# A fused attention and feed-forward layer: maxima of the weights fetched later, x's first tiles loaded in two pieces, v products placed earlier

## The chip, the cores and the metric

The kernel runs on one core of a Trainium2 chip. Its time is the device time of one execution in microseconds (us). The core has five engines with queues of their own: TensorE (PE; its weight loads are shown as PEld), VectorE (DVE), ScalarE (ACT), GpSimd (POOL) and SyncE (SP), which here only issues DMAs. Engines meet only at semaphores; each works through its own queue in the order in which the program was written.

## The reference

```
x   = x + attention(layernorm(x))       # x: 4 x 1024 x 256, f32; 16 heads of 128
x   = x + ffn(layernorm(x))             # hidden size 704
attention: softmax(q k^T / sqrt(128)) v for each head, times w_out
ffn:       quantize(w) = clip(round(w / mean|w|), -1, 1)
           (sigmoid(h w1^T) * (h w2^T)) w3^T, all three weights quantized
```

The inputs are float32, and the kernel splits each float16 operand into a high and a low half and makes three products (high by high, low by high, high by low) in place of one.

## The kernel before

There are 64 heads over the four batch rows (a head here is one head of one batch row), and each has two chunks of 512 query rows. A chunk g passes through these steps: TensorE makes four score tiles (128 queries by 1024 keys, `score_tile`); DVE takes each tile's maximum (`maximum`) and the bias from it; ScalarE makes the exponential and casts it to its high half p_hi; GpSimd subtracts to get the low half p_lo; SP turns both halves with transposing DMAs (`turn_high`, `turn_low`) into pT; TensorE makes the p v products in four parts (`pv_part`), then the product with w_out (`out_unit`); DVE scales the rows and adds them to acc (`row_scales`, `add_out`).

A body is four chunks, r = 0 to 3, that is two heads; there are 32 bodies, some looped and some, the first among them, written out (`bodies`). A chunk is cut into four quarters, i = 0 to 3. The program of each engine lists by hand, quarter by quarter, what it issues. In chunk r the scores are those of the next chunk, the first two p v parts (i = 2, 3) are those of this one, its last two parts follow in the next chunk (i = 0, 1), and beside them TensorE makes a later head's q (r even) or k (r odd) products (`kq_unit`, i = 0 and 1) and v products (`v_unit`, i = 2). These use two banks u_ps0 and u_ps1 in turn with the out products. The first q or k product of a chunk needs a bank that the out products of two chunks ago left, so it waits for `add_out`'s first pair (acc_a).

The weights of a head are scaled by powers of two, for which the maximum over the whole tile is needed. For every second chunk the path is: SP loads w_raw and wo_raw at i = 0 of an even chunk (`raw_load`, `raw_wo`); DVE takes the maxima within each partition (`w_maximum`, lines 1079 and 1081); SP writes them to DRAM as one row (`values_out`, line 332) and reads that row back into all partitions (`values_in`, line 335); DVE reduces it at i = 3 of the odd chunk (`w_scale`, line 1086), with three small steps in between other work; ScalarE, DVE and GpSimd then split the weights. SP's queue holds all these DMAs and the eight transposes of each chunk in one order (line numbers 323 and 327 for high and low transposes).

In the first body SP also loads the feed-forward weights in six parts (`ffn_half`, lines 364 to 371), three at the end of chunk 0 and three at the end of chunk 1. ScalarE sums their magnitudes one by one in quarters 10 to 15 of that body (`magnitude`, line 889), ahead of the exponential of the same quarter.

In the prologue ScalarE's queue loads x in three parts: tiles 0 to 3, tiles 4 to 8, and the rest. DVE takes the statistics of the first four tiles (line 1015), then the maximum of w_raw, then the aggregates (line 1129), then the next tiles; from there a chain of small steps on DVE leads to the first normalised rows, which TensorE turns.

Of the kernel before, what the change touches and what calls it, by code (L numbers as in the profile page):

```python
# [16 lines left out]
KD = D // P  # L17
# [45 lines left out]
def layer(nc, x, w_qkv, w_out, w1t, w2t, w3t, out, rows):  # L63
    ctx = ExitStack()
    with ctx:
# [94 lines left out]

        x_in = [sem("x_in0"), sem("x_in1"), sem("x_in2")]
        ident_zero, ident_set = sem("ident_zero"), sem("ident_set")
# [150 lines left out]
        def _(sp):  # L313
# [68 lines left out]
            def body(it, norms, first=False, pre=False, last=False, end=None):  # L382
                for r in range(BODY):
# [19 lines left out]
                    for i in range(CT):  # L403

                        pvs, tiles = sp.compute_val(g), sp.compute_val(4 * g + 5 + i)
                        sp.wait_ge(ident_set, 1)
                        if not (first and r == 0):
                            sp.wait_ge(pv_hi, pvs)
                        sp.wait_ge(p_hi, tiles)
                        turn_high((r + 1) % 2, i)  # L410
                        sp.wait_ge(ident_set, 1)
                        if not (first and r == 0):
                            sp.wait_ge(pv_done, pvs)
                        sp.wait_ge(p_lo, tiles)
                        turn_low((r + 1) % 2, i)
                        if r == BODY - 1 and i >= 1:
                            for c, tile in norm_tiles(it, norms)[i - 1:i]:
                                turn_rows(it, c, tile)
                        if i == 2 and maxima:
                            sp.wait_ge(ident_set, 1)  # L420
                            sp.wait_ge(w_max, n + 2)
                            if pre and r == 2:
                                sp.wait_ge(sum_in, 16)
                            values_out(rows_of(z, 2), both(W_MAX, z), max_out[z])
                        if i == 3 and maxima:
                            sp.wait_ge(ident_set, 1)
                            sp.wait_ge(max_out[z], 16 * turn)
                            values_in(rows_of(z, 2), 2, max_in[z])
                        if first and r < 2 and i == CT - 1:
                            for j in range(3 * r, 3 * r + 3):  # L430
                                ffn_half(j)
                        if i == 0 and pre and r == 0:
                            sp.wait_ge(sum_out, 16)
                            sp.wait_ge(tile_lo, it)
                            values_in(sums, 3, sum_in, sum_spread)
# [95 lines left out]
        def _(pe):  # L531
# [135 lines left out]
            def body(it, norms, first=False, pre=False, last=False, end=None):  # L667
                for r in range(BODY):
# [21 lines left out]
                    for i in range(CT):  # L690

                        if not (last and r == BODY - 1):
# [3 lines left out]
                            score_tile(((r + 1) // 2) % 2, (r + 1) % 2, i)  # L696

                        if i < 2:
                            if not (first and r == 0):
# [25 lines left out]
                        if i == 1 and has_kq(r, last):  # L725
# [6 lines left out]
                            else:  # L732
                                kq_unit(1, par, 1, x_next, bank_b(r))
                        if i == 2 and has_v(r, last):
                            if has_kq(r, last):
                                pe.wait_ge(kq_lo, 2 * g + 7)
                            else:
                                pe.wait_ge(acc_a, g - 1)
                            v_unit(1 - par, r % 2, x_same if r < 2 else x_next, bank_a(r))
                        if i == 3:  # L740
# [52 lines left out]
        def _(act):  # L793
# [45 lines left out]

            act.dma_start(acc_t[:, 0:CT, :], x_v[:, 0:CT, :]).then_inc(x_in[0], 16)  # L840
            act.wait_ge(cst_set, 1)
            nc.scalar.copy(cst[:, 62:63], cst[:, 63:64]).then_inc(table_set, 1)
            act.wait_ge(table_set, 1)
            act.dma_start(acc_t[:, CT:AHEAD, :], x_v[:, CT:AHEAD, :]).then_inc(x_in[1], 16)
            act.wait_ge(x_in[1], 16)
            act.dma_start(acc_t[:, AHEAD:TILES, :], x_v[:, AHEAD:TILES, :]).then_inc(x_in[2], 16)
            act.wait_ge(first_scaled, 1)
# [130 lines left out]
        def _(dve):  # L978
# [143 lines left out]

            dve.wait_ge(x_in[0], 16)
            for c in range(CT):
                last = tile_stats(c, c)
            step(last)
            w_maximum(0, 16 * KD, wo=False).then_inc(first_max, 1)
            for c in range(CT):
                nc.vector.bn_aggr(mv[:, c, :], stats[:, c, :])
            dve.wait_ge(x_in[1], 16)  # L1130
            dve.wait_ge(ident_set, 1)
# [144 lines left out]
            def body(it, norms, first=False, pre=False, last=False, end=None):  # L1276
# [3 lines left out]
                def norm_step(m):  # L1280
# [3 lines left out]
                    if m == 0:  # L1284
                        if first:
                            dve.wait_ge(x_in[2], 16)
                        else:
                            dve.wait_ge(tile_out, rows_by(it, norms))
# [24 lines left out]
                for r in range(BODY):  # L1313
# [3 lines left out]
                    for i in range(CT):  # L1317
# [24 lines left out]
                        if i == 3 and has_v(r, last):  # L1342
                            dve.wait_ge(v_hi, g + 3)
                            v_low(1 - par, r % 2, bank_a(r))
                        if scaling:
                            w_scale(scaled, None, 2, scales)
# [22 lines left out]
                        if scaling:  # L1369
                            w_scale(scaled, None, 3, scales)  # L1370
                        if i == 2 and r % 2 == 0 and not (last and r == 2):
                            w_maximum(1 - r // 2, 16 * (KD + (KD + 1) * (it + 1 + r // 2))).then_inc(w_max, 1)
                        if m >= 0:
# [116 lines left out]
```

## Time and profile before

| quantity | value |
|---|---|
| median of 3 runs | 2146.33 us (2145.4 to 2146.87) |
| the profiled execution, its own time | 2145.78 us |
| its span in the profile | 2143.6 us |
| busy: PE, DVE, ACT, POOL | 2120.4, 1764.7, 1619.1, 1163.6 us |
| granted TensorE clock, mean | 0.999 of full |
| packets of SP's DMA queue | 80.2% of the span of 16 DMA engines |

How to read it: the span is what the profiler saw between first and last instruction; the execution's own time is 2.2 us longer. Busy time is summed over the whole span. Whether an engine's work or idle time counts is seen in the chain of waits and in the idle time that stands in brackets behind a row of the timeline, with what ended it.

### The profile page before, as it was taken

To read this page: it belongs to the slowest core of one execution; us is meant where nothing else is said; L and a number is where in the kernel's file an instruction comes from. 1 tells how busy PE (TensorE), PEld (TensorE's weight loads), DVE (VectorE), ACT (ScalarE), POOL (GpSimd) and SP (SyncE) were. 2 spreads that over 40 slices of the span, in tenths; PEclk is the share of its full clock that TensorE was granted. 3 is DMA by queue.
4 is the path that set the end of the run, shared out by engine and by line. 5 is a ranking of instruction groups with operands and counts; after the bars stand their busy time and mean duration, and the time that the engine had idled before them with its cause. 6 is when DMAs were issued, how large, how long until landed. Compare 5 with 4: busy or idle time off the path is not lost.

```text
span 2143.6 us, 46393 instructions
## 1 busy us (share of the span) xinstructions
PE 2120.4 (99%) x13016; PEld 1145.5 (53%) x13016; DVE 1764.7 (82%) x4086; ACT 1619.1 (76%) x2346; POOL 1163.6 (54%) x619
## 2 busy tenths in 40 slices
PE   7999999999999999999999999999999999999999
PEld 4455555555555555555555555555555555555555
DVE  7688778878888888888888888888888888888876
ACT  6777777777777777777777777777777777777644
POOL 3555555555555565555556555565555555555400
PEclk9999999999999999999999999999999999999999
DMA  7998888888998888888888888888988889898621
GB/s 177 188 162 159 157 157 158 162 154 158 161 161 158 158 163 156 161 161 162 157 162 161 155 162 160 164 156 156 167 152 160 159 160 158 158 164 157 123 60 39
DMA packets 1201900, 330.09 MB, mean 154 GB/s; under 512 B 1125232, under 2 KB 1201328, under 8 KB 1201840
## 3 DMA queue, kind: packets, MB, share of 16 engines
q1 hardware_dynamic: 1197696, 325.16, 80.2%
q10 hardware_dynamic: 4144, 4.19, 0.6%
q8 instruction: 30, 0.49, 0.1%
q14 instruction: 30, 0.25, 0.1%
HBM read 49.28 MB, written 4.26 MB: 25 GB/s over the span
## 4 chain that ended last, share of the span: by engine, by line
PE 95%; DVE 2%; SPq 1%; DMA 1%; ACT 1%; issue 0%; POOL 0%; DVEq 0%; ACTq 0%; POOLq 0%
PE o_ps L601 30%; PE s_ps L585 30%; PE u_ps L563 15%; PE u_ps L575 8%; PE u_ps L613 4%; PE o_ps L613 4%; PE s_ps L660 3%; PE o_ps L782 1%; PE u_ps L782 1%; SPq L327 0%; DVE stage L1424 0%; DVE mx L1221 0%; ACT prob L815 0%; DMA wo_raw<-w_out 0%; DMA w_raw<-w_qkv 0%
## 5 line engine op out<-in xcount | busy, mean ns | idle before, releaser
L502 POOL TENSOR_TENSOR p_hl<-prob,p_hl 128x1024 f16<-128x1024 f32 x512 | 1090.8, 2131 | 838.2 <-ACT p_hl L824 838.2
L815 ACT ACTIVATE prob<-s_ps,nbias,cst 128x1024 f32<-128x1024 f32 x512 | 616.1, 1203 | 397.2 <-DVE nbias L1223 395.6
L1221 DVE TENSOR_REDUCE mx<-s_ps 128x1 f32<-128x1024 f32 x512 | 625.9, 1222 | 275.9 <-PE s_ps L585 269.6
L601 PE MATMUL o_ps<-pT,v 128*128 128x512 f16 x3072 | 746.2, 379 | 2.9 <-DMA pT<-p_hl 2.9
L585 PE MATMUL s_ps<-kT,qT 128*128 128x512 f16 x3072 | 746.8, 379 | 0.1
L824 ACT CAST p_hl<-prob 128x1024 f16<-128x1024 f32 x512 | 535.1, 1045 | 44.8 <-ACT prob L815 1.3
L601 PEld LDWEIGHTS o_ps<-pT,v 128*128 128x128 f16 x3072 | 300.1, 98 | 366.0 <-issue 4.5
L585 PEld LDWEIGHTS s_ps<-kT,qT 128*128 128x128 f16 x3072 | 295.0, 98 | 306.5 <-issue 0.7
L563 PE MATMUL u_ps<-xnT,w_hl 128*128 (+1 forms) x1518 | 370.3, 380 | 3.1 <-DVE acc L1248 3.1
L563 PEld LDWEIGHTS u_ps<-xnT,w_hl 128*128 128x128 f16 x1518 | 148.5, 98 | 183.1 <-issue 4.6
L575 PEld LDWEIGHTS u_ps<-w_hl,xnT 128*128 (+1 forms) x3048 | 180.8, 98 | 29.7
L575 PE MATMUL u_ps<-w_hl,xnT 128*128 128x128 f16 x3048 | 190.9, 219 | 0.0
L1223 DVE TENSOR_SCALAR nbias<-mx,cst 128x1 f32<-128x1 f32 x512 | 109.6, 214 | 18.1
L1248 DVE SCALAR_TENSOR_TENSOR acc<-u_ps,rlm,acc 128x256 f32 (+1 forms) x256 | 111.6, 477 | 15.4 <-DVE rlm L1238 14.0
L1248 DVE SCALAR_TENSOR_TENSOR acc<-o_ps,rlm,acc 128x256 f32 (+1 forms) x256 | 111.6, 477 | 0.0
L613 PE MATMUL u_ps<-wo_hl,o_hl 128*128 128x256 f16 x768 | 104.7, 273 | 0.4 <-issue 0.3
L613 PE MATMUL o_ps<-wo_hl,o_hl 128*128 128x256 f16 x768 | 104.8, 273 | 0.0
L815 ACT ACTIVATION_READ_ACCUMULATOR prob<-s_ps,nbias,cst 128x1 f32 x512 | 97.7, 191 | 0.0
L613 PEld LDWEIGHTS u_ps<-wo_hl,o_hl 128*128 128x128 f16 x768 | 75.0, 98 | 36.9 <-issue 1.3
L1203 DVE SCALAR_TENSOR_TENSOR kT<-u_ps,kT 128x512 f16<-128x512 f32 x127 | 86.9, 684 | 5.1 <-ACT kT L802 0.9
L1145 DVE SCALAR_TENSOR_TENSOR w_hl<-w_raw,cst,w_hl 128x768 f16<-128x768 f32 x63 | 89.9, 1428 | 0.1
L1208 DVE SCALAR_TENSOR_TENSOR v<-u_ps,v 128x512 f16<-128x512 f32 x127 | 86.7, 682 | 2.5 <-ACT v L806 1.3
(121 smaller groups left out, 1570.5 us busy)
## 6 DMA issues: line engine op xcount, KB each, us to landing
w_raw<-w_qkv SPq DMA_DIRECT2D x132, 192.0 KB, 2.8
pT<-p_hl SPq DMA_TRANSPOSE x1024, 3.2
wo_raw<-w_out SPq DMA_DIRECT2D x64, 128.0 KB, 2.7
stage<-rows SPq DMA_DIRECT2D x64, 128.0 KB, 3.9
out<-acc SPq DMA_DIRECT2D x15, 256.0 KB, 2.1
acc<-x ACTq DMA_DIRECT2D x1, 2944.0 KB, 12.1
rows<-cst SPq DMA_DIRECT2D x64, 1.0 KB, 3.3
xnT<-stage SPq DMA_TRANSPOSE x47, 2.5
```

The costliest lines, as they stand in the source:

```text
L502: nc.gpsimd.tensor_tensor(p_hl[:, i, LO, :], prob[:, i, :], p_hl[:, i, HI, :], ALU.subtract).then_inc(p_lo, 1)
L563: last = nc.tensor.matmul(bank[:, :], w_hl[:, par, a, k, which * HD:(which + 1) * HD], xnT[:, b, k, bass.ds(x0 + c * CH, CH)], start=n == ...
L575: last = nc.tensor.matmul(bank[:, j * HD:(j + 1) * HD], xnT[:, b, k, bass.ds(x0 + c * CH + j * P, P)], w_hl[:, par, a, k, 2 * HD:3 * HD], ...
L585: last = nc.tensor.matmul(s_ps[i % 2][:, half * CH:(half + 1) * CH], qT[:, par, a, c * CH + i * P:c * CH + (i + 1) * P], kT[:, par, b, hal ...
L601: mm = nc.tensor.matmul(o_ps[c_par][:, :], v[:, par, a, t * P:(t + 1) * P], pT[:, c_par, b, t, :], start=m == 0, stop=m == len(PV) - 1)
L613: last = nc.tensor.matmul(bank[:, j * D:(j + 1) * D], o_hl[:, a, i * P:(i + 1) * P], wo_hl[:, par, b, :], start=n == 0, stop=n == 2)
L815: nc.scalar.activation(prob[:, i, :], s_ps[i % 2][:, :], ACT.Exp, bias=nbias[:, c:c + 1], scale=col(EXP_SC + head_par), accum_out=rsum[:, ...
L824: nc.scalar.copy(p_hl[:, i, HI, :], prob[:, i, :]).then_inc(p_hi, 1)
L1145: nc.vector.scalar_tensor_tensor(out=w_hl[:, par, LO, :, :], in0=w_raw[:, par, :, :], scalar=col(W_MUL + 2 * par), in1=w_hl[:, par, HI, :, :],
L1221: nc.vector.reduce_max(mx[:, c:c + 1], s_ps[i % 2][:, :], X).then_inc(s_max, 1)
L1223: nc.vector.tensor_scalar(nbias[:, c:c + 1], mx[:, c:c + 1], col(EXP_NSC + head_par), LN_P, ALU.mult, ALU.add).then_inc(s_bias, 1)
L1248: last = nc.vector.scalar_tensor_tensor(out=acc[:, z], in0=bank[:, j * D:(j + 1) * D], scalar=rlm[:, RW * c_mod + t:RW * c_mod + t + 1], i ...
```

## The change

Four moves in the order of the engines' programs, with no operation added except one DMA:

1. x's tiles 0 to 3 are loaded by two DMAs of two tiles each, with a semaphore each, and DVE waits for them in turn. The four aggregates stand ahead of the maximum of w_raw.
2. On DVE, `w_maximum` moves from the end of quarter 2 of an even chunk to quarter 3, behind v's low half and ahead of the row scales.
3. On SP, `values_out` moves from behind the transposes of quarter 2 to between the two transposes of quarter 3, and `values_in` from behind quarter 3 of the even chunk to behind the two transposes of quarter 0 of the odd chunk. The feed-forward weights are loaded at the ends of chunks 0 and 2 in place of 0 and 1.
4. On TensorE, `v_unit` moves in quarter 2 (the third quarter) from behind the first p v part to ahead of it, with its waits.

```diff
--- before.py
+++ after.py
@@ -158,7 +158,7 @@
         u_ps = [pb("u_ps0"), pb("u_ps1")]
 
 
-        x_in = [sem("x_in0"), sem("x_in1"), sem("x_in2")]
+        x_in = [sem(f"x_in{j}") for j in range(4)]
         ident_zero, ident_set = sem("ident_zero"), sem("ident_set")
         cst_set = sem("cst_set")
 
@@ -408,6 +408,12 @@
                             sp.wait_ge(pv_hi, pvs)
                         sp.wait_ge(p_hi, tiles)
                         turn_high((r + 1) % 2, i)
+                        if i == 3 and maxima:
+                            sp.wait_ge(ident_set, 1)
+                            sp.wait_ge(w_max, n + 2)
+                            if pre and r == 2:
+                                sp.wait_ge(sum_in, 16)
+                            values_out(rows_of(z, 2), both(W_MAX, z), max_out[z])
                         sp.wait_ge(ident_set, 1)
                         if not (first and r == 0):
                             sp.wait_ge(pv_done, pvs)
@@ -416,18 +422,12 @@
                         if r == BODY - 1 and i >= 1:
                             for c, tile in norm_tiles(it, norms)[i - 1:i]:
                                 turn_rows(it, c, tile)
-                        if i == 2 and maxima:
-                            sp.wait_ge(ident_set, 1)
-                            sp.wait_ge(w_max, n + 2)
-                            if pre and r == 2:
-                                sp.wait_ge(sum_in, 16)
-                            values_out(rows_of(z, 2), both(W_MAX, z), max_out[z])
-                        if i == 3 and maxima:
+                        if i == 0 and r % 2 == 1:
                             sp.wait_ge(ident_set, 1)
                             sp.wait_ge(max_out[z], 16 * turn)
                             values_in(rows_of(z, 2), 2, max_in[z])
-                        if first and r < 2 and i == CT - 1:
-                            for j in range(3 * r, 3 * r + 3):
+                        if first and r % 2 == 0 and i == CT - 1:
+                            for j in range(3 * (r // 2), 3 * (r // 2) + 3):
                                 ffn_half(j)
                         if i == 0 and pre and r == 0:
                             sp.wait_ge(sum_out, 16)
@@ -695,6 +695,12 @@
                             pe.wait_ge(s_exp, 4 * g + 3 + i)
                             score_tile(((r + 1) // 2) % 2, (r + 1) % 2, i)
 
+                        if i == 2 and has_v(r, last):
+                            if has_kq(r, last):
+                                pe.wait_ge(kq_lo, 2 * g + 7)
+                            else:
+                                pe.wait_ge(acc_a, g - 1)
+                            v_unit(1 - par, r % 2, x_same if r < 2 else x_next, bank_a(r))
                         if i < 2:
                             if not (first and r == 0):
 
@@ -731,12 +737,6 @@
                                 kq_unit(0, 1 - par, 1, x_same if r == 0 else x_next, bank_b(r))
                             else:
                                 kq_unit(1, par, 1, x_next, bank_b(r))
-                        if i == 2 and has_v(r, last):
-                            if has_kq(r, last):
-                                pe.wait_ge(kq_lo, 2 * g + 7)
-                            else:
-                                pe.wait_ge(acc_a, g - 1)
-                            v_unit(1 - par, r % 2, x_same if r < 2 else x_next, bank_a(r))
                         if i == 3:
                             if not (first and r == 0):
                                 if has_kq(r, last):
@@ -837,13 +837,15 @@
                 nc.scalar.activation(wo_hl[:, par, HI, :], wo_raw[:, par, :], ACT.Copy,
                                      scale=col(W_MUL + 2 * par + 1)).then_inc(wo_high, 1)
 
-            act.dma_start(acc_t[:, 0:CT, :], x_v[:, 0:CT, :]).then_inc(x_in[0], 16)
+            for j in range(2):
+                t = slice(CT // 2 * j, CT // 2 * (j + 1))
+                act.dma_start(acc_t[:, t, :], x_v[:, t, :]).then_inc(x_in[j], 16)
             act.wait_ge(cst_set, 1)
             nc.scalar.copy(cst[:, 62:63], cst[:, 63:64]).then_inc(table_set, 1)
             act.wait_ge(table_set, 1)
-            act.dma_start(acc_t[:, CT:AHEAD, :], x_v[:, CT:AHEAD, :]).then_inc(x_in[1], 16)
-            act.wait_ge(x_in[1], 16)
-            act.dma_start(acc_t[:, AHEAD:TILES, :], x_v[:, AHEAD:TILES, :]).then_inc(x_in[2], 16)
+            act.dma_start(acc_t[:, CT:AHEAD, :], x_v[:, CT:AHEAD, :]).then_inc(x_in[2], 16)
+            act.wait_ge(x_in[2], 16)
+            act.dma_start(acc_t[:, AHEAD:TILES, :], x_v[:, AHEAD:TILES, :]).then_inc(x_in[3], 16)
             act.wait_ge(first_scaled, 1)
             split_high(0)
 
@@ -1120,14 +1122,15 @@
                                              2.0 ** -60, 1.0 / W_SCALE, ALU.max, ALU.mult))
                 nc.vector.reciprocal(cst[:, both(W_MUL, par)], cst[:, both(W_INV, par)]).then_inc(first_scaled, 1)
 
-            dve.wait_ge(x_in[0], 16)
             for c in range(CT):
+                if c % 2 == 0:
+                    dve.wait_ge(x_in[c // 2], 16)
                 last = tile_stats(c, c)
             step(last)
-            w_maximum(0, 16 * KD, wo=False).then_inc(first_max, 1)
             for c in range(CT):
                 nc.vector.bn_aggr(mv[:, c, :], stats[:, c, :])
-            dve.wait_ge(x_in[1], 16)
+            w_maximum(0, 16 * KD, wo=False).then_inc(first_max, 1)
+            dve.wait_ge(x_in[2], 16)
             dve.wait_ge(ident_set, 1)
             for c in range(CT, CT + 2):
                 tile_stats(c, c)
@@ -1283,7 +1286,7 @@
                         dve.wait_ge(tile_step, TILE_STEPS * it + min(m, TILE_STEPS))
                     if m == 0:
                         if first:
-                            dve.wait_ge(x_in[2], 16)
+                            dve.wait_ge(x_in[3], 16)
                         else:
                             dve.wait_ge(tile_out, rows_by(it, norms))
                         if norms[1]:
@@ -1342,6 +1345,8 @@
                         if i == 3 and has_v(r, last):
                             dve.wait_ge(v_hi, g + 3)
                             v_low(1 - par, r % 2, bank_a(r))
+                        if i == 3 and r % 2 == 0 and not (last and r == 2):
+                            w_maximum(1 - r // 2, 16 * (KD + (KD + 1) * (it + 1 + r // 2))).then_inc(w_max, 1)
                         if scaling:
                             w_scale(scaled, None, 2, scales)
                         if m >= 0:
@@ -1368,8 +1373,6 @@
                             row_scales(r, g, par, begins=first and r == 0)
                         if scaling:
                             w_scale(scaled, None, 3, scales)
-                        if i == 2 and r % 2 == 0 and not (last and r == 2):
-                            w_maximum(1 - r // 2, 16 * (KD + (KD + 1) * (it + 1 + r // 2))).then_inc(w_max, 1)
                         if m >= 0:
                             norm_step(m + 2)
                         at = CT * r + i
```

## Rows read from the trace of the kernel before

**Rows 1.** The page, part 1: busy us, share of the span, instructions by engine.
```profile
PE 2120.4 (99%) x13016; PEld 1145.5 (53%) x13016; DVE 1764.7 (82%) x4086; ACT 1619.1 (76%) x2346; POOL 1163.6 (54%) x619
```

**Rows 2.** List of waits of TensorE: total us, times, longest.
```profile
PE o_ps L601 <- DMA pT<-p_hl: 2.9, 3, 1.2
```

**Rows 3.** Timeline of TensorE: start, us, engine, line, operation, idle before and releaser.
```profile
42.58 1.46 PE L601 MATMUL o_ps<-pT,v 128*128 128x512 f16 x6 [0.64 <-DMA pT<-p_hl]
...
58.22 1.46 PE L601 MATMUL o_ps<-pT,v 128*128 128x512 f16 x6 [1.19 <-DMA pT<-p_hl]
...
67.35 1.46 PE L563 MATMUL u_ps<-xnT,w_hl 128*128 128x512 f16 x6
...
75.02 1.46 PE L601 MATMUL o_ps<-pT,v 128*128 128x512 f16 x6 [1.04 <-DMA pT<-p_hl]
...
87.38 2.74 PE L563 MATMUL u_ps<-xnT,w_hl 128*128 128x512 f16 x6 [3.08 <-DVE acc L1248]
```

**Rows 4.** Windows: stretch, length, busy (PE, PEld, DVE, ACT, POOL), clock, DMA share, GB/s.
```profile
87.38:88.70 1.32, 1.32 (x4) 0.50 (x5) 1.28 (x3) 1.32 (x2) 0.43 (x1) 0.50 0.98 187
```

**Rows 5.** Timeline of ScalarE's queue in the prologue.
```profile
7.77 0.39 ACTq L846 DMA_DIRECT2D acc<-x  x1
```

**Rows 6.** Timeline of VectorE (DVE), first body.
```profile
42.04 0.68 DVE L1203 SCALAR_TENSOR_TENSOR qT<-u_ps,qT 128x512 f16<-128x512 f32 x1
...
63.74 0.41 DVE L1086 TENSOR_REDUCE cst<-stage 128x2 f32<-128x256 f32 x1
...
65.97 0.74 DVE L1248 SCALAR_TENSOR_TENSOR acc<-u_ps,rlm,acc 128x256 f32<-128x256 f32 x2
...
82.94 0.42 DVE L1079 TENSOR_REDUCE cst<-wo_raw 128x1 f32<-128x256 f32 x1 [6.25 <-DMA wo_raw<-w_out]
```

**Rows 7.** Timeline of SyncE's queue, first body.
```profile
54.29 0.53 SPq L332 DMA_DIRECT2D rows<-cst  x1
...
58.20 0.91 SPq L364 DMA_DIRECT2D stage<-w1t  x2
...
62.26 3.75 SPq L327 DMA_TRANSPOSE pT<-p_hl  x1
...
74.29 0.57 SPq L364 DMA_DIRECT2D stage<-w2t  x1
...
81.34 1.40 SPq L327 DMA_TRANSPOSE pT<-p_hl  x1
```

**Rows 8.** DMA issues from 57.7, from 74.2, whole span: KB each, us to landing.
```profile
stage<-rows SPq DMA_DIRECT2D x1, 128.0 KB, 5.7
...
stage<-w2t SPq DMA_DIRECT2D x1, 352.0 KB, 3.7
...
stage<-rows SPq DMA_DIRECT2D x64, 128.0 KB, 3.9
```

**Rows 9.** Timeline of ScalarE, chunk 3.
```profile
91.62 0.78 ACT L889 ACTIVATE stage<-stage 128x704 f16<-128x704 f32 x1
```

**Rows 10.** Timeline of all engines, two chunks amid the loop.
```profile
1018.81 0.94 DVE L1081 TENSOR_REDUCE cst<-w_raw 128x1 f32<-128x768 f32 x1
...
1022.36 0.88 DVE L1248 SCALAR_TENSOR_TENSOR acc<-u_ps,rlm,acc 128x256 f32 x2
...
1024.10 2.13 POOL L502 TENSOR_TENSOR p_hl<-prob,p_hl 128x1024 f16<-128x1024 f32 x1 [2.06 <-ACT p_hl L824]
...
1024.59 1.18 PEld L563 LDWEIGHTS u_ps<-xnT,w_hl 128*128 128x128 f16 x6
...
1029.93 1.46 SPq L327 DMA_TRANSPOSE pT<-p_hl  x1
...
1036.79 0.41 DVE L1086 TENSOR_REDUCE cst<-stage 128x2 f32<-128x256 f32 x1
```

**Rows 11.** Timeline of VectorE and GpSimd (POOL), last body.
```profile
2013.85 2.13 POOL L502 TENSOR_TENSOR p_hl<-prob,p_hl 128x1024 f16<-128x1024 f32 x1 [0.68 <-ACT p_hl L824]
...
2014.75 1.25 DVE L1238 TENSOR_SCALAR rlm<-rl,cst 128x5 f32<-128x5 f32 x1
```

## The prediction

> **What bounds the kernel now.** The page's first part comes first: TensorE is busy 99% of the span [rows 1], so outside its own idle time there is nothing to win, and each new idle stretch costs its full length. The list of TensorE's waits comes next. Three waits for transposes of p make 2.9 us together [rows 2], and the timeline places these and one more: 0.64, 1.19 and 1.04 us at 42.58, 58.22 and 75.02, each ahead of the first p v products of a chunk, and 3.08 us ahead of a q product at 87.38 [rows 3]. All four lie in the first body. The last costs more than it lasts: in the 1.3 us from 87.38 on the granted clock is 0.50, the lower level of 1.2 GHz [rows 4], and those six products take 2.74 us where the same six took 1.46 at 67.35 [rows 3]. That is 1.3 us more. From 100 us to the end of attention no wait of TensorE is left, so the moves inside the loop can't speed it up; they can only spoil it. What can go is 0.6 + 1.2 + 1.0 + 3.1 + 1.3 = 7.2 us, and a little in the prologue.
>
> **The change part by part.**
>
> **x in two pieces, bn_aggr ahead of the weight maximum.** The aggregates move into DVE's wait for w_raw. Behind the maximum, DVE next needs x tiles 4 to 8, and these land no sooner than now: ScalarE, which waits for the same semaphore, issues its third load at 7.77 [rows 5], just when DVE now begins these tiles. So nothing is won. One more issue on ScalarE's queue (0.39 us, same row) goes ahead of that load; the DMA engines are full then, so I take +0.1 us, between -0.1 (late start hidden, a little won) and +0.4 (the whole issue).
>
> **v products ahead of the first p v products.** They fill 1.34 us in front of a wait for a transpose. In the first chunk they have a wait of their own: the q half before them must have left the bank, and DVE does that from 42.04 to 42.72 [rows 6], later than the transpose lands (42.58). So +0.2 there. At 58.22 the wait is 1.19 us, less than the v products, and the k half that they need is out by then: -1.2. From there on nothing waits at this place anyway. In the loop v starts 1.3 us sooner; no wait of TensorE stands there now, and the half before it has left the bank by the end of the score tile.
>
> **The feed-forward loads.** Three stay at the end of chunk 0, three move from the end of chunk 1 to the end of chunk 2, behind the weight loads of chunk 2. Today these weight loads queue behind them, and DVE sits 6.25 us at 82.94 for wo_raw [rows 6]; this delays acc and gives the 3.08 us at 87.38. That goes, and so does the 1.04 at 75.02 (its transposes are no longer late relative to TensorE): -1.0 - 3.1 - 1.3 = -5.4.
>
> **The maxima a quarter later.** The write of the maxima moves behind the last high transpose, and the read back moves from ahead of the first loads to behind them and behind two transposes of chunk 1. This is what I expect to be late next. In the queue of the kernel before: the write at 54.29, two transposes, the read, loads from 58.20, second transpose of the next chunk at 62.26, done at 66.01 [rows 7]. Without the read in front, the loads start at 57.6. From the first load to the end of the second transpose it was 7.8 us in this group and, with the second one (74.29 to 82.74), 8.45 us with three weight issues (2.3 us) in between [rows 7]. I take 6.5, between 4.1 (issue times alone) and 7.8. So the read is issued at 64.1. It took 5.7 us in this place and 3.9 as the median [rows 8]: 4.5 gives 68.6, with 65.6 and 71.1 as ends. DVE, in order, wants it in the last quarter of chunk 1, where it stood at 63.74 [rows 6] and, with TensorE 1.0 sooner, would stand at 62.7. Queued behind the wait are v's low half, the row scales and both additions to acc; from this read to the end of the first pair it was 63.74 to 66.71, 3.0 us [rows 6]. So acc is ready at 71.6. The q product at 67.35 waits for it, which would be at 66.35: 5.25 us, and as this is more than 3.08, the low clock again, 1.3. Together +6.55, between +3.6 and +9.1.
>
> The second group of loads now ends chunk 2. By the same steps it is issued at about 92. ScalarE takes the magnitude of the fourth piece at 91.62 [rows 9], now before it lands: the first load of that group needed 3.7 us [rows 8], so 95.7. That is 4.1 us later than it starts now, at a time when TensorE is where it was before (+6.55 and -5.4 make +0.1 by then, with the terms ahead). Behind that wait on ScalarE stand the rest of its work for chunk 3 and, at the end, v's high half, for which DVE's row scales wait; ScalarE idles a quarter of the time and makes up about half. The second read of maxima, 92 + 6.5 + 4.5 = 103, comes some 2 us after DVE's turn as well. I take +2.0, between 0 (both hidden) and +4.1.
>
> **In the loop**, 62 times. The weight maximum costs DVE 0.42 [rows 6] plus 0.94 [rows 10] less overlap, 1.2 us. It used to fill DVE's wait for the last score tile; now it stands ahead of the row scales. The addition to acc ended at 1023.24 and the weight load that needs it started at 1024.59 [rows 10]: 1.35 us in the chunks with the normalised rows, 1.5 in the others, some 30 of each. So 0.15 to 0.3 us is left, and the cost is nothing, by the smallest of margins. If the margin is gone, each tenth of a microsecond counts 62 times. The read of the maxima, a quarter later, is issued behind the low transpose at 1029.93; with POOL 0.6 us later that is 1031.9. DVE wants it at 1036.79 [rows 10]: 4.9 us, against a median landing of 3.9 [rows 8]. Three places where the queue lags 2 us will wait: +0.5, between 0 and +3. Ternary steps in the last bodies leave one smaller margin: +0.3.
>
> Sum: 0.1 + 0.2 - 1.2 - 5.4 + 6.55 + 2.0 + 0.5 + 0.3 = +3.05 us. The profiled execution took 2145.78 us (span 2143.6 and 2.2 around it), 0.55 below the median of 2146.33. So 2148.8 by its own time, 2149.3 beside the median.
>
> **The rivals.** Changes of up to 0.2% (4.3 us) can't be told from none.
>
> 1. *The new waits are short.* The read lands at 65.6, the clock stays up and the second group hides: 0.3 - 1.2 - 5.4 + 2.3 + 0.5 = -3.5, or 2142.8; at the very best, -5. For it: the silence in the DMA queue after 58.20 may have been the read's own. Against it: the read can't overtake loads in its queue. Chance 0.15, a third of it over 0.2%.
>
> 2. *The margin on acc is gone (the other side).* Place: the first k product of every second chunk. It decides as soon as row scales and addition end over 1.35 us later than now. 0.15 us each, 62 times, is +9: 2158. For it: the margin is one tenth of the maximum's cost. Against it: both durations are constant in the trace. Chance 0.15.
>
> 3. *The read comes later still,* at 71.1 and likewise in chunk 3: +2.5 and +2, so 2154. For it: 5.7 us and 3.75 us in this very place [rows 7, 8]. Against: the second group went faster. Chance 0.15.
>
> 4. *DVE's row scale meets GpSimd.* Once, at 2014.75, that tiny operation took 1.25 us and ended with a GpSimd subtraction that ran from 2013.85 for 2.13 us [rows 11]; it ends otherwise before GpSimd begins. In the loop it moves from 1022.15 to 1023.35, and GpSimd begins at 1024.10 [rows 10]: 0.5 us of room. Were it missed, one microsecond of DVE, less the margin, would be lost 62 times: +50, 2200. Chance 0.05. The Trainium skill ("SBUF — State Buffer", "Who interferes with whom") says that DVE and GpSimd take turns on a shared port as an exclusive lock, the later one waiting for the whole instruction, and that tensor_reduce is exempt on this chip; by that rule the maximum itself may stand anywhere, but what it pushes may not. The row at 2014.75 agrees.
>
> **How the numbers follow.** My forecast has 0.50: one wait takes the place of another, 2149.3, from 2147 to 2152 in itself. Over all cases: faster 0.07 (a third of rival 1, and what I don't see), same 0.53 (most of the forecast, the rest of 1), slower 0.40 (rivals 2 to 4 and the upper end of the forecast). The range 2142.8 to 2156.0 takes in rivals 1 and 3 and the lower edge of 2.
>
> **What would show it.** In the list of waits, 6.25 us for wo_raw gone, and instead DVE waiting some 5 us for stage<-rows near 68 us, and ScalarE near 95 us for a feed-forward load. TensorE: no wait at 58 and 75, one of about 5 us near 71 with granted clock 0.5 behind it, one or two of about 1 us near 101 to 106, none after 110. Wrong: if the read near 65 us lands before DVE comes to it, or if TensorE shows waits for acc all along the loop.

## The result: 2161.0 us, slower by 0.7%, and the profile after

The changed kernel takes 2161.01 us (median of 4 runs, 2160.18 to 2162.11), the kernel before in the same comparison 2145.86. The ratio is 1.0073, with a 95% interval of 1.0061 to 1.0085. The forecast of 2149.3 and its range up to 2156.0 were both too low. The profiled execution took 2160.18 us, with a span of 2158.3.

The page's first part (busy us, share, count) against [rows 1], and TensorE's waits against [rows 2] (total us, times, longest):

```profile
PE 2128.0 (99%) x13016; PEld 1147.3 (53%) x13016; DVE 1758.2 (81%) x4086; ACT 1619.3 (75%) x2346; POOL 1160.4 (54%) x619
```

```profile
PE u_ps L563 <- DVE acc L1251: 6.3, 2, 4.9
...
PE o_ps L601 <- issue: 3.2, 15, 0.2
```

The waits for transposes are gone, one of 4.9 us for acc is there, and fifteen small ones that end with "issue". To find the 14.7 us, both traces are cut at the same instructions (the first turned rows; the product with w_out in the third chunk of the second body and in the last body):

| stretch | predicted | profile after against before |
|---|---|---|
| prologue, to the first turned rows | +0.1 | +0.70 |
| first body and what follows it, to 150 us | +2.15 | +2.56 |
| loop, up to the last body, 1865 us | +0.5 | +11.24 |
| ending | +0.3 | +0.15 |

The first body went nearly as forecast. TensorE's timeline after (start, us, engine, line, operation, idle before and what ended it; the lines have moved by 2 or 3):

```profile
42.99 1.51 PE L575 MATMUL u_ps<-w_hl,xnT 128*128 128x128 f16 x24 [0.75 <-DVE qT L1206]
71.48 2.74 PE L563 MATMUL u_ps<-xnT,w_hl 128*128 128x512 f16 x6 [4.90 <-DVE acc L1251]
99.14 1.47 PE L585 MATMUL s_ps<-kT,qT 128*128 128x512 f16 x6 [0.82 <-ACT prob L815]
...
107.60 1.47 PE L563 MATMUL u_ps<-xnT,w_hl 128*128 128x512 f16 x6 [1.41 <-DVE acc L1251]
```

Against [rows 3] the waits at 58, 75 and 87 us are gone, and one of 4.90 us at 71.48 has come. The chain that leads to it, on SP, VectorE and, for the second group of loads, ScalarE:

```profile
58.03 1.05 SPq L364 DMA_DIRECT2D stage<-w1t  x2
...
61.01 4.12 SPq L327 DMA_TRANSPOSE pT<-p_hl  x1
65.22 0.53 SPq L335 DMA_DIRECT2D stage<-rows  x1
```

```profile
68.45 0.42 DVE L1088 TENSOR_REDUCE cst<-stage 128x2 f32<-128x256 f32 x1 [5.56 <-DMA stage<-rows]
```

```profile
97.01 0.79 ACT L891 ACTIVATE stage<-stage 128x704 f16<-128x704 f32 x1 [4.18 <-DMA stage<-w2t]
```

The read of the maxima is issued at 65.22, behind the loads and a transpose that sat 4.12 us, and VectorE gets it at 68.45; the forecast had 64.1 and 68.6. Two misses cancel here: the read is issued 1.1 us later than forecast, and it is there 3.2 us after its issue in place of 4.5. Behind the wait the clock is at its lower level for longer than the 1.3 us of [rows 4]; windows of TensorE (stretch, length, busy and count, granted clock, DMA share, GB/s):

```profile
71.48:75.70 4.22, 4.22 (x11) 0.53 1.28 182
75.70:78.00 2.30, 2.30 (x13) 1.00 0.78 129
```

That is 4.22 x 0.47 = 2.0 us. What was not forecast is the loop. One chunk of it in the changed kernel, TensorE first, then VectorE:

```profile
1006.51 1.46 PE L585 MATMUL s_ps<-kT,qT 128*128 128x512 f16 x6
1007.80 1.75 PE L575 MATMUL u_ps<-w_hl,xnT 128*128 128x128 f16 x24
1009.76 1.46 PE L601 MATMUL o_ps<-pT,v 128*128 128x512 f16 x6 [0.21 <-issue]
```

```profile
1006.62 0.69 DVE L1206 SCALAR_TENSOR_TENSOR kT<-u_ps,kT 128x512 f16<-128x512 f32 x1
```

The 24 v products take 1.75 us, where 1.50 is usual, and the p v products start 1.96 us after them in place of 1.34. Their idle time is put down to "issue": no wait is open. The granted clock is 1.00. In all, chunk 1 takes 16.22 to 16.24 us in bodies 9 to 22 and 16.36 in body 8, where the others take 15.60; in bodies 23 to 27 it takes 15.85 to 15.88. 14 x 0.63 + 0.76 + 5 x 0.27 = 10.9 us: nearly the whole of the loop's loss.

### The profile page after: what moved, and what is told of

Same layout as the page of the kernel before. It is cut to its first block, busy times and chain, and to the rows that moved or that the text cites. A ratio compares the mean times of both kernels' runs of the same rounds, so it can differ in the third digit from the quotient of the medians.

```text
span 2158.3 us, 46393 instructions
## 1 busy us (share of the span) xinstructions
PE 2128.0 (99%) x13016; PEld 1147.3 (53%) x13016; DVE 1758.2 (81%) x4086; ACT 1619.3 (75%) x2346; POOL 1160.4 (54%) x619
## 4 chain that ended last, share of the span: by engine, by line
PE 93%; DVE 2%; ACT 1%; SPq 1%; issue 1%; DMA 1%; POOL 0%; ACTq 0%; DVEq 0%; POOLq 0%
PE o_ps L601 29%; PE s_ps L585 29%; PE u_ps L563 15%; PE u_ps L575 8%; PE u_ps L613 4%; PE o_ps L613 4%; PE s_ps L660 3%; PE o_ps L782 1%; PE u_ps L782 1%; SPq L327 1%; ACT prob L815 1%; DVE mx L1224 0%; SPq L323 0%; DVE acc L1251 0%; DVE stage L1427 0%
## 5 line engine op out<-in xcount | busy, mean ns | idle before, releaser
L585 PEld LDWEIGHTS s_ps<-kT,qT 128*128 128x128 f16 x3072 | 300.4, 98 | 338.3 <-ACT prob L815 2.8
L601 PEld LDWEIGHTS o_ps<-pT,v 128*128 128x128 f16 x3072 | 294.7, 98 | 338.5 <-issue 6.1
```

What stands on the lines that cost most here:

```text
L585: last = nc.tensor.matmul(s_ps[i % 2][:, half * CH:(half + 1) * CH], qT[:, par, a, c * CH + i * P:c * CH + (i + 1) * P], kT[:, par, b, hal ...
L601: mm = nc.tensor.matmul(o_ps[c_par][:, :], v[:, par, a, t * P:(t + 1) * P], pT[:, c_par, b, t, :], start=m == 0, stop=m == len(PV) - 1)
```

## The experiments

Theory A, as it stood at first: the v products wait for the low half of k (VectorE, line 1206) to leave their bank. In the kernel before, it left 1.79 us ahead of them: VectorE ends at 999.58, the products start at 1001.37.

```profile
998.89 0.69 DVE L1203 SCALAR_TENSOR_TENSOR kT<-u_ps,kT 128x512 f16<-128x512 f32 x1
```

```profile
1001.37 1.50 PE L575 MATMUL u_ps<-w_hl,xnT 128*128 128x128 f16 x24
```

Moved ahead of 1.29 us of products, they have a lead of 0.49 (1006.62 + 0.69 to 1007.80), and with so short a lead TensorE's queue, which stood at the wait, does not get ahead of products that take 56 ns each. Rival B: the loss comes from somewhere else in the change, the maxima above all. "Lead" below is this distance from VectorE's end to the first v product.

**The v products alone.** The kernel before, with the block of `v_unit` moved as in the change and nothing else:

```diff
+                        if i == 2 and has_v(r, last):
+                            ...
+                            v_unit(1 - par, r % 2, x_same if r < 2 else x_next, bank_a(r))
                         if i < 2:
```

> The kernel before with one part of the change: the v products ahead of the first p v part. Theory A (the loop's loss comes from this move alone: the wait of the v products for the q or k half's low part is released too shortly before them, so TensorE's queue is not filled ahead of their 48 short instructions): 0.62 us more in each of the 15 bodies that normalise two tiles and 0.27 in each of the 5 that follow, 10.8 in all, less 1.0 in the first body: 2155.7 (2154.5 to 2157). Rival B (it comes from the maxima, whose place on DVE uses up the margin on acc): no loss in the loop, 2144.9 (2144 to 2146.5).

2155.6 us (2154.11 to 2156.55), ratio 1.0047 (1.0030 to 1.0063). Chunk 1 shows the same 16.22 and 15.85. The move alone makes the loss; B falls.

**All but the v products.** The changed kernel, this block put back.

> The changed kernel with the v products back behind the first p v part. Theory A: every chunk of the loop takes 15.60 us, the first body keeps its wait of about 5 us near 71 us and the prologue its 0.7: 2150 (2149 to 2151.5). Rival B: the loop keeps its loss, 2160 to 2162.

2150.71 us (2148.13 to 2154.72), ratio 1.0028 (1.0018 to 1.0038), every chunk of the loop 15.60. The rest of the change costs some 5 us. In the profiled execution, whose span is 2.6 us longer than that of the kernel before, the first body has 2.3 of it.

**The lead given back.** The changed kernel; in chunk 1 VectorE takes k's low half ahead of the statistics of the rows (0.75 us):

```diff
-                        if m >= 0:
+                        late = r == 1 and i == 1
+                        if m >= 0 and not late:
                             norm_step(m)
...
+                        if m >= 0 and late:
+                            norm_step(m)
+                            out_scale(1 - par, 0)
...
-                            if i == 1:
+                            if i == 1 and not late:
                                 out_scale(1 - par, 0)
```

> The changed kernel, v products still ahead, but on DVE in the second quarter of chunk 1 the k half's low part is taken ahead of the statistics of the rows in place of behind them. Nothing changes on TensorE. Theory A: the lead of that release over the v products grows from 0.49 us to over 1.1, the 0.62 and 0.27 go, 2150 (2149 to 2151.5). Rival B, and a rival C (the v products at this place are slow for a reason of their own, as the register work in front of them): 2160 to 2162.

2150.74 us (2150.18 to 2154.11), the lead 1.61 us, every chunk of the loop 15.60, with the v products still ahead. It is not their place that costs, but their place with this lead.

**The loads of x alone.** The kernel before, with x's first tiles in two pieces and the aggregates ahead of the maximum.

> The kernel before with x's first tiles in two pieces and the aggregates ahead of the weight maximum. If the prologue's 0.70 us is the two loads' (the third load of x is issued 0.5 us later and lands as much later, with a longer landing): TensorE turns the first rows at 14.6 in place of 13.9 and DVE waits over 1 us for x. If it is not: 13.9. The time itself moves too little to tell.

One run, 2145.16 us, first rows turned at 13.92 us (13.89 before). The eight profiled executions with these loads turn them at 13.63 to 14.98, 14.25 in the mean, the seven without at 13.68 to 14.21, 13.98 in the mean. So the +0.70 above is mostly scatter of a landing; the difference of the means, 0.27, lies within the -0.1 to +0.4 forecast and does not stand clear of that scatter.

**The lead taken away elsewhere.** The first kernel of this section, with six small maxima on VectorE, whose results are read by nothing, ahead of k's low half in chunk 3 of bodies 1 to 27; then with three and with four:

```diff
+                        if i == 1 and r == 3 and not first and not last and not pre and end is None:
+                            for x in range(6):
+                                nc.vector.reduce_max(cst[:, 48 + x:49 + x], ident[:, :], X)
```

> The kernel before with the v products ahead (as in the first experiment), and in chunk 3 of the 27 looped bodies six small maxima of a constant tile on DVE ahead of the k half's low part, whose results nothing reads. They shorten the lead of that release over the v products, which is 1.6 us there, to some 0.5 to 0.7. Theory A (the lead decides): chunk 3 of those bodies loses 0.4 to 0.7 us, as chunk 1 does, and the time is 2167 to 2175. Rival C (something of chunk 1 alone): chunk 3 keeps its 15.60 us and the time is 2155.6.

> v products ahead as in e1_v_only, and three small maxima of VectorE (six in e5_late_kq, whose results are read by nothing here either) ahead of the low half of k in chunk 3 of 27 looped bodies. Six cost 1.24 us of VectorE and left 0.45 us between the end of the low half of k and the v products, so one is worth about 0.2 us. Three leave about 1.05 us. Theory A (the loss depends on this lead: 0.62 us at 0.49, 0.27 at 0.88, none at 1.03) expects chunk 3 at 15.60 us as in e1_v_only, so the time of e1_v_only, 2155.6 (2153 to 2158). A rival in which the loss grows in proportion to the work added to VectorE (six brought 13.8 us) expects half of it, 2162.5.

> As e9_three_small with four small maxima, whose results are read by nothing: the lead in chunk 3 is then about 0.85 us. Theory A expects chunk 3 of the 27 bodies at about 15.87 us (the loss of 0.27 that a lead of 0.88 had), so 2155.6 + 27 x 0.27 = 2163 (2160 to 2165). The proportional rival expects 2155.6 + 9.2 = 2164.8, and the same time per small maximum as e9_three_small.

2169.41 us with six (2168.61 and 2170.21), 2161.27 with four (2160.05 to 2162.02), 2158.74 with three (2158.19 to 2159.06). The fifth and sixth together cost 8.1 us, the fourth 2.5: not in proportion, as the rival had it. Three were to cost nothing by A, and the time lies above its range. Of the 3.1 us more than with v alone the loop has 1.9 (0.07 to 0.12 in 21 of the chunks, 0.31 in one); in the profiled executions the rest is in the first body, which this edit leaves alone. Over all runs the loss of a chunk by its lead is (the first pass through a loop loses 0.06 to 0.25 us more, for a reason that stays open):

| lead, us | loss, us | lead + 1.34 + loss |
|---|---|---|
| 0.45 | 0.65 | 2.44 |
| 0.49 | 0.62 | 2.45 |
| 0.84 | 0.26 | 2.44 |
| 0.88 | 0.25 to 0.28 | 2.47 to 2.50 |
| 1.03 | 0.07 | 2.44 |
| 1.37 and more | 0 | |

So the p v products can't start until 2.45 us after the release; 1.34 of that is covered by the v products, and the lead has to be 1.11 us. But in some chunks this did not hold. With six maxima, chunk 3 lost 0.65 in bodies 1 to 22, and in bodies 23 to 27, at the same lead, nothing. The timeline of two such chunks, one of each kind:

```profile
1172.34 1.78 PE L575 MATMUL u_ps<-w_hl,xnT 128*128 128x128 f16 x24
1174.34 1.46 PE L601 MATMUL o_ps<-pT,v 128*128 128x512 f16 x6 [0.21 <-issue]
...
1741.95 1.50 PE L575 MATMUL u_ps<-w_hl,xnT 128*128 128x128 f16 x24
1743.29 1.46 PE L601 MATMUL o_ps<-pT,v 128*128 128x512 f16 x6
```

Chunk 1 of body 28 of the changed kernel, too, has a lead of only 0.66 and loses nothing. Lead alone, theory A as it stood, is therefore not the cause. The difference is in line 575: the rows of xnT are found from the batch, `it // 8`. In a loop whose bodies span two batches this is a register; in bodies 23 to 27 chunk 3 works for `(it + 1) // 8`, which is 3 throughout and a constant, as in the bodies that are written out. The trace of the changed kernel shows what the register brings, as rows of line 575 on the queue of the weight loads (PEldq; count, then the minimum, median and maximum in ns):

```profile
L575 PEldq FUSED_REGOPS  x1008: 46/46/51, 144.3 to 1763.7; - x168
L575 PEldq ALU_OP  x336: 32/32/32, 143.8 to 1762.2; - x168
```

These are 84 times 12 and 84 times 4: the chunks of bodies 1 to 27 in which the batch is a register number 14 + 60 + 10 = 84. Each has 12 x 46 + 4 x 32 = 680 ns of register work just ahead of and among its 24 products. The Trainium skill ("Perfetto Trace Analysis", "Sequencer Loop") says that an engine's sequencer reads one instruction after another, pushes those for the engine into a queue and starts control instructions in its own microcode. These rows agree: the register instructions stand in the rows of the queue (PEldq) and not in the engine's busy time. The runs below give the price.

**Without the register instructions, in two ways.** The changed kernel, with the v products of chunk 1 in looped bodies always reading batch 0 (this leaves out the right rows of the other batches); and the changed kernel, with TensorE's loop cut at the batches:

```diff
-                            v_unit(1 - par, r % 2, x_same if r < 2 else x_next, bank_a(r))
+                            fixed = r == 1 and not isinstance(it, int)
+                            v_unit(1 - par, r % 2, 0 if fixed else x_same if r < 2 else x_next, bank_a(r))
```

```diff
+                with engine.Fori(BODIES_B, 2 * BODIES_B) as it:
+                    body(it, norms=(True, True))
+                with engine.Fori(2 * BODIES_B, TILES - AHEAD) as it:
+                    body(it, norms=(True, True))
+                body(TILES - AHEAD, norms=(False, True))
+                with engine.Fori(3 * BODIES_B, BODIES - ENDING) as it:
+                    body(it, norms=(False, True))
```

> The changed kernel, but in chunk 1 of the looped bodies the v products read the rows of batch 0 whatever the batch (this leaves out the right rows of batches 1 to 3). The 16 register instructions that stand among these 24 products are then gone; the order, the waits and the lead of k's low half (0.49 us in bodies 8 to 22, 0.88 in 23 to 27) stay. If it is these instructions that make TensorE's queue slower than the products (2.45 us from the release to the p v products behind, against 1.34 of products), chunk 1 takes 15.60 us everywhere and the time is 2161.0 - 10.8 = 2150.2 (2148.5 to 2152). If the lead alone counts (theory A as it stood), nothing changes: 2161.

> The changed kernel with TensorE's loop over bodies 8 to 27 cut at the batches (8 to 15, 16 to 22, 23 alone, 24 to 27), so that in chunk 1 the batch is a constant and the 16 register instructions are not there; the work and its order are the same. If the register instructions are the cause, 2150.2 (2148.5 to 2152) as for e12_fixed_rows, up to 1 us more if a branch more at each cut costs something. If the lead alone counts, 2161.

2152.05 us (2149.06 to 2152.79) and 2149.61 us (2148.68 to 2151.23), against 2161.01 and 2150.71 without the move of v. The first is just above its range; its profiled execution has a new wait of 2.33 us in the last body, told of below. In both every chunk 1 of the loop is back at 15.60, at the lead that lost 0.62. The cut loop, TensorE and VectorE:

```profile
1003.87 1.50 PE L584 MATMUL u_ps<-w_hl,xnT 128*128 128x128 f16 x24
1005.21 1.46 PE L610 MATMUL o_ps<-pT,v 128*128 128x512 f16 x6
```

```profile
1002.69 0.69 DVE L1215 SCALAR_TENSOR_TENSOR kT<-u_ps,kT 128x512 f16<-128x512 f32 x1
```

```profile
L584 PEldq FUSED_REGOPS  x360: 46/46/51, 144.9 to 1035.5; - x180
```

The lead is 0.49 again, 360 register instructions are left of 1008 (30 chunks of 12), and the p v products follow after 1.34 us. So the loss needs both: rows whose address is in a register, with the register instructions that this brings among short products, and a release less than 1.11 us ahead of them. Both runs take away the register address and its instructions together; what part each has is not shown. The first body, where the address is a constant, shows how short a lead can then be: in the changed kernel VectorE ends 0.06 us ahead of the v products at 42.99, and the p v products follow 1.35 us behind their start, at 44.34.

```profile
42.25 0.68 DVE L1206 SCALAR_TENSOR_TENSOR qT<-u_ps,qT 128x512 f16<-128x512 f32 x1
```

**The first body: the order of SP's queue.** Without the move of v, the first group of feed-forward loads goes behind the read of the maxima (quarter 0 of chunk 1); then the second group too (quarter 0 of chunk 2). The edit of the second, without the lines that put v back:

```diff
-                        if first and r % 2 == 0 and i == CT - 1:
-                            for j in range(3 * (r // 2), 3 * (r // 2) + 3):
+                        if first and r in (1, 2) and i == 0:
+                            for j in range(3 * (r - 1), 3 * (r - 1) + 3):
```

> The changed kernel with the v products back, and the first three feed-forward loads behind the read of the maxima in chunk 1 in place of ahead of it. If the wait of DVE near 68 us comes from the loads ahead of the read: the read lands near 64.5, TensorE's wait falls from about 4 us to 1 or 2 and its clock stays up there; the second group still makes ScalarE wait; 2146.5 (2145 to 2149). If the read is late for another reason: 2150.7.

> As the one before, and the last three feed-forward loads behind the first two transposes of chunk 2 in place of the end of chunk 2. If ScalarE's wait for the fourth load makes TensorE's waits of 1.3 and 1.4 us near 98 and 106 us: these go, 2144.5 (2143 to 2147). If not: as the one before.

2147.88 us (2145.63 to 2148.63), ratio 1.0014 (1.0005 to 1.0023), and 2144.59 (2143.45 to 2145.50), ratio 1.0001 (0.9992 to 1.0011). The wait for acc fell from 3.84 to 2.30 us (1 to 2 was expected, with the clock staying up; it fell to its lower level here too), and the waits at 98 and 106 went with the second group. With both groups moved the time is back at that of the kernel before, so the 5 us of the change without v come from the order of these loads, as the forecast had it. The 2.30 us of the second run do not: VectorE still waits 2.13 us for the read, now issued ahead of the loads, and a row scale behind it takes 1.06 us in place of 0.23 beside a GpSimd subtraction (66.63 and 65.54 us).

**A better kernel?** The kernel before, with the second group in quarter 0 of chunk 2 and v ahead in chunks 1 and 2 of the first body alone; and the same with the six parts one by one:

```diff
-                        if first and r < 2 and i == CT - 1:
+                        if first and (r, i) in ((0, CT - 1), (2, 0)):
...
+                        v_ahead = first and r in (1, 2)
```

```diff
+            FFN_AT = ((0, 3), (1, 0), (1, 1), (1, 2), (1, 3), (2, 2))
...
+                        if first and (r, i) in FFN_AT:
+                            ffn_half(FFN_AT.index((r, i)))
```

> The kernel before with its maxima and x where they were, the last three feed-forward loads behind the first two transposes of chunk 2, and the v products ahead in chunks 1 and 2 of the first body alone. What the change was able to win without its new waits: the waits at 58, 75 and 87 us and the low clock behind the last go, 2139 (2138 to 2141.5). If another wait is next: 2142 to 2146.

> The kernel before, with the v products ahead in chunks 1 and 2 of the first body alone (as in e8_best) and the six parts of the feed-forward weights one by one, at the ends of the fourth quarter of chunk 0, of the four quarters of chunk 1 and of the third quarter of chunk 2. e8_best still waited 0.58, 1.24 and 2.04 us on TensorE for transposes of p that stood behind three parts at once. If it is the three together that hold the transposes up, the waits of 1.24 and 2.04 fall to under 0.5 each: 2144.0 - 2.5 = 2141.5 (2140 to 2143). If the DMA engines as a whole are full in the first body, the same waits come at other places: 2143 to 2146.

2144.0 us (ratio 0.9997, 0.9988 to 1.0006) and 2143.87 (0.9995, 0.9986 to 1.0004): both too little to tell from no change, where 2139 and 2141.5 were forecast. With the loads moved, the transposes behind them are late: 1.24 us at 75.96 and 2.04 at 92.59 in the first of the two. Spreading the parts was to take these waits away; it did not. TensorE's waits in the second, in its first body:

```profile
42.84 1.46 PE L602 MATMUL o_ps<-pT,v 128*128 128x512 f16 x6 [0.60 <-DMA pT<-p_hl]
75.07 1.45 PE L602 MATMUL o_ps<-pT,v 128*128 128x512 f16 x6 [0.84 <-DMA pT<-p_hl]
84.22 1.47 PE L564 MATMUL u_ps<-xnT,w_hl 128*128 128x512 f16 x6 [1.21 <-DVE acc L1256]
93.10 1.49 PE L602 MATMUL o_ps<-pT,v 128*128 128x512 f16 x6 [2.22 <-DMA pT<-p_hl]
```

The sum is 4.9 us, against 3.9 in the first: the waits come at other places, which is what the second theory there said. That the DMA engines as a whole are full is not shown by this.

## Why the prediction was wrong

**The step that failed** is the v products in the loop, costed at nothing: "no wait of TensorE stands there now, and the half before it has left the bank by the end of the score tile". Both are true. It asked whether the release comes before the products, not how long before, and not what the queue does between. It comes 0.49 us before, and 1.11 are needed where the rows' address is in a register. Measured: +10.9 us in place of 0, nearly all of the 11.7 by which the forecast was short. None of the rivals had this mechanism. The trace of before held three numbers that could have raised the question: the lead of 1.79, the 1.29 by which the move shortens it, and the 680 ns of register instructions of line 575, in these rows. The 1.11 stands in no row of it; only the runs showed it.

```profile
L575 PEldq FUSED_REGOPS  x1008: 46/46/51, 141.0 to 1750.6; - x168
L575 PEldq ALU_OP  x336: 32/32/32, 140.6 to 1748.4; - x168
```

**The clock behind the new wait.** The term was 1.3 us; it was 2.0 in this execution. The step behind it, that a wait longer than 3.08 us brings the lower level again, does not hold in every run: see the last section.

**The new wait** (5.25 with its bounds): right in place and mechanism. TensorE waited 4.90 us at 71.48, and VectorE got the read at 68.45 (forecast 68.6); that the size fits so well is partly luck, as the issue was 1.1 us later and the landing 1.3 us shorter than forecast. The experiments on SP's queue confirm the loads as a cause: the read moved ahead of them takes 1.5 us from a wait of 3.84.

**The second group of loads** (+2.0): right in place and sum, with luck in the parts. ScalarE waits 4.18 us for it (forecast 4.1), but both the landing (97.0 in place of 95.7) and ScalarE's own turn came over 1 us later than forecast. Of this 0.82 and 1.41 reach TensorE, at 99.14 and 107.60. The second has a part that was not forecast here: the row scale at 105.80 takes 0.84 us in place of 0.23 and ends with a GpSimd subtraction that ran from 104.48 for 2.13.

**The waits at 58, 75 and 87** went as forecast. The wait at 42 is 0.75 in place of 0.64; +0.2 was forecast.

**The margin on acc** (rival 2) held, as costed: no wait of TensorE for acc in the loop. The total of 2161 is near the 2158 of this rival, but it came by another way. **The read of the maxima in the loop** (+0.5) is late once after the first body, by 0.69 us at 2016.25.

**VectorE and GpSimd** (rival 4) did not meet in the loop of the changed kernel, only in its first body, at 105.80, and where they met before, now at 2029.61. In the run with fixed rows they met once more, earlier in the last body. The read of the maxima came 1.0 us later there than in the changed kernel (a wait of 1.72 against 0.69), which pushed a row scale of 0.23 us into a GpSimd subtraction; it took 1.47 and ended with it, at 2010.1:

```profile
2008.62 1.47 DVE L1242 TENSOR_SCALAR rlm<-rl,cst 128x5 f32<-128x5 f32 x1
```

```profile
2007.94 2.12 POOL L502 TENSOR_TENSOR p_hl<-prob,p_hl 128x1024 f16<-128x1024 f32 x1 [1.22 <-ACT p_hl L825]
```

The late landing and the 1.24 us of this meeting come to about the 2.33 us that TensorE then waited, and the six products behind the wait took 2.72 in place of 1.46. The mechanism and its price of about 1 us were as forecast, and the loop escaped it, as forecast. The rule cited in the prediction agrees with both rows.

## What to carry to other kernels

Before short products are moved towards a wait, look at how long ahead of them its release comes, not only whether it comes first, and list the register instructions of their line: what is free behind a long lead may cost on every pass of a loop behind a short one. "issue" as releaser, with the clock at full, pointed to the engine's own queue here. Bounds of a loop that make an index a constant can be worth more than the order of the work: here 11.4 us (2161.0 against 2149.6).

## What was not expected of the hardware

- Twenty-four products of 128 columns with 16 register instructions among them kept TensorE's queue busy for 2.45 us from the release of the wait to the next group. With a constant address it was at most 1.41 (0.06 + 1.35, in the first body), which is 1.04 less; the register rows sum to 0.68, so their own time does not account for all of it, and the rest stays open.
- The lower level of the clock behind a wait is not one price. After 3.27 us of waiting at 86.36 (the first experiment) the granted clock stayed at 1.00; after 4.74 us at 70.99 (k's low half first) it was at 0.50 for 5.5 us, a loss of 2.75. Nor is it tied to the longest waits: behind 2.22 us at 93.10 (the six parts one by one) it was at 0.50 from 94.40 to 97.00, and behind 3.82 us at 70.23 (the cut loop) from there to 76.00, a loss of 2.9. The windows of the first two, in this order:

```profile
86.36:90.00 3.64, 3.64 (x17) 1.00 1.11 162
```

```profile
70.99:76.50 5.51, 5.51 (x13) 0.50 0.95 202
```

The kernel before lost 1.3 us after 3.08 us of waiting [rows 3, 4]. What decides this isn't settled here; a term of this kind should be given as 0 to 2.9, as these runs have it.
